# Mamba scan: GpSimd's product of a state one dBu later, log1p's products at state 3, softplus at states 8, 11 and 14

**Profiler page.** The page is one execution under the profiler, slowest core; times in us unless marked ns, Lnnn a source line. Parts: engine busy times, 40 slices in busy tenths (PEclk is TensorE's granted clock), DMA queues, the critical chain, the costliest instruction groups (busy, mean ns, idle before and its releaser), DMA issues. The chain is left out here.

```text
span 4945.2 us, 64084 instructions
## 1 busy us (share of the span) xinstructions
PE 4332.3 (88%) x18792; PEld 2735.3 (55%) x18792; DVE 3596.4 (73%) x4593; ACT 3099.7 (63%) x7020; POOL 2954.7 (60%) x2190
## 2 busy tenths in 40 slices
PE   6888888888888888777776989999999899999998
PEld 3545555555544554555554666666666366666663
DVE  4999998998999999999995655555565355555563
ACT  5666666666666666677774556666654366666553
POOL 4888888888888888888883334344332044344330
PEclk8999999999999999999997999999999999999999
DMA  4333334333333333333331000000000000000000
GB/s 150 132 130 129 129 129 137 129 132 129 130 137 130 132 129 129 130 138 140 136 139 37 0 15 1 0 1 0 1 7 17 15 1 0 0 0 0 7 0 17
DMA packets 88464, 360.94 MB, mean 73 GB/s; under 512 B 11424, under 2 KB 18496, under 8 KB 88224
## 3 DMA queue, kind: packets, MB, share of 16 engines
q1 hardware_dynamic: 88224, 358.23, 20.4%
HBM read 353.47 MB, written 4.72 MB: 72 GB/s over the span
## 5 line engine op out<-in xcount | busy, mean ns | idle before, releaser
L242 PE MATMUL banks<-st,ident 128*128 128x320 f32 (+1 forms) x4096 | 1336.2, 462 | 483.2 <-POOL st L558 265.7
L550 POOL TENSOR_TENSOR dbu<-dtx,Bb 128x640 f32<-128x640 f32 x1024 | 1554.5, 1547 | 0.1
L382 ACT ACTIVATE banks<-dt,aneg 128x320 f32<-128x320 f32 x2048 | 1000.2, 521 | 527.9 <-DVE st L474 515.7
L242 PEld LDWEIGHTS banks<-st,ident 128*128 128x128 f32 x4096 | 787.6, 203 | 975.5 <-DVE st L474 381.5
L466 DVE TENSOR_TENSOR_SCAN banks<-banks,dbu 128x641 f32<-128x641 f32 x768 | 1143.7, 1489 | 143.9 <-POOL dbu L550 81.2
L1254 POOL TENSOR_TENSOR pb_s<-pb_s,rc_s 128x512 f32<-128x512 f32 x512 | 521.4, 1039 | 789.8 <-DVE rc_s L1211 789.8
L1205 DVE TENSOR_REDUCE nmx_s<-banks 128x2 f32<-128x512 f32 x512 | 330.0, 686 | 532.5 <-PE banks L1033 532.5
L474 DVE TENSOR_TENSOR st<-banks,Cb 128x640 f32<-128x640 f32 (+1 forms) x768 | 606.7, 790 | 57.9 <-DVE banks L466 0.5
L1148 ACT ACTIVATE pb_s<-banks,nmx_s 128x256 f32<-128x256 f32 x1024 | 470.9, 472 | 249.9 <-DVE nmx_s L1205 249.9
L558 POOL TENSOR_TENSOR st<-st,Cb 128x640 f32<-128x640 f32 (+1 forms) x256 | 376.3, 1470 | 227.0 <-DVE st L466 225.5
L938 POOL TENSOR_TENSOR pb_x<-pb_x,rc_x 128x1024 f32<-128x1024 f32 x96 | 182.6, 1902 | 377.0 <-DVE rc_x L885 377.0
(11 more groups left out here) (146 smaller groups left out, 6402.8 us busy)
## 6 DMA issues: line engine op xcount, KB each, us to landing
Bb<-scratch SPq DMA_DIRECT2D x256, 640.0 KB, 3.8
Cb<-scratch SPq DMA_DIRECT2D x256, 640.0 KB, 3.8
scratch<-bcf SPq DMA_DIRECT2D x64, 40.0 KB, 3.4
hT<-in_xT SPq DMA_DIRECT2D x1, 2048.0 KB, 8.9
cwb<-in_cw SPq DMA_DIRECT2D x8, 256.0 KB
out_xT<-hT SPq DMA_DIRECT2D x8, 256.0 KB, 2.1
wi<-in_wi SPq DMA_DIRECT2D x4, 256.0 KB
weights<-in_L_qT SPq DMA_DIRECT2D x1, 512.0 KB, 3.8
```

The source lines that it names most:

```text
L242: mm = pe.matmul(PY[:, h, used(n):TOK], ident[:], STH[i % RING][:, h, used(n):TOK], start=False, stop=(i == NS - 1))
L382: e = a(DAH[i % 2][:, h, :TOK], dt[n % 2][:, h, :], ACT.Exp, scale=aneg[layer(n) % 2][:, h, i:i + 1])
L550: gp.tensor_tensor(DBUH[i % RING][:, :, :TOK], dtx[n % 2][:], bcast(Bb[i // CHUNK][:, i % CHUNK, :], 1, HALF), ALU.mult).then_inc(s["dbu"], 1)
```

**Timings so far.**

| What | Value |
|---|---|
| Time, median of three runs | 4944.16 us (4940.16 to 4946.38) |
| Profiled execution, its own time | 4947.0 us |
| Its span | 4945.2 us |
| VectorE scans (L466), mean of one | 1489 ns in PSUM, 1483 ns into `st` |
| GpSimd dBu (L550), mean of one | 1547 ns |
| ScalarE decay (L382), mean of one of two halves | 521 ns |
| VectorE busy over the span | 3596.4 us (73%) |
| GpSimd busy over the span | 2954.7 us (60%) |

**Task.**

```python
def mamba_block(x, ip_w, cw, cb, xp_w, dtp_w, dtp_b, A_log, Dp, op_w):
    xz = jnp.einsum('bsd,ed->bse', x, ip_w)
    xi, z = jnp.split(xz, 2, axis=-1)
    xi = silu(causal_conv(xi, cw) + cb)              # 4 taps, per channel
    xdbl = jnp.einsum('bse,fe->bsf', xi, xp_w)
    dt, Bm, Cm = jnp.split(xdbl, [DR_, DR_ + DS_], axis=-1)
    dt = jax.nn.softplus(jnp.einsum('bsr,er->bse', dt, dtp_w) + dtp_b)
    A = -jnp.exp(A_log)                              # 256 channels x 16 states
    dA = jnp.exp(dt[..., None] * A)
    dBu = dt[..., None] * Bm[:, :, None, :] * xi[..., None]
    def step(h, t):
        da, dbu, c = t
        h = da * h + dbu
        return (h, jnp.einsum('bes,bs->be', h, c))
    _, ys = jax.lax.scan(step, h0, ...)
    y = ys.transpose(1, 0, 2) + xi * Dp
    return jnp.einsum('bse,de->bsd', y * jax.nn.silu(z), op_w)
```

**Change tried.** GpSimd issues the C-product of its state i three dBu behind, where it was two. VectorE does the three log1p products of the next step after scan 3, where it did them after scan 9, and waits for each square by itself. ScalarE makes those squares and the lead term earlier, from state 14 of one step to state 1 of the next. GpSimd's three softplus parts stand at states 8, 11 and 14, where they stood at 11, 12 and 13.

```diff
     BY_POOL = (1, 4, 7, 10)
+    SOFTPLUS_AT = (8, 11, 14)
...
             def lead(n):
-                act.wait_ge(s["sqr"], n * NQ + NQ)
+                act.wait_ge(s["sqr"], n * NQ + 1)
...
-                    0: lambda: square(n + 2) if far else None,
-                    1: lambda: copy_z(n + 1, 0) if more else None,
+                    0: lambda: (squares(n + 1, (2,)) if more else None, square(n + 2) if far else None),
+                    1: lambda: (squares(n + 1, (3,)), copy_z(n + 1, 0)) if more else None,
                     2: lambda: copy_z(n + 1, 1) if more else None,
                     3: lambda: norm(n + 2) if far else None,
-                    4: lambda: squares(n + 1, (1,)) if more else None,
-                    5: lambda: squares(n + 1, (2,)) if more else None,
-                    6: lambda: squares(n + 1, (3,)) if more else None,
-                    7: lambda: lead(n + 1) if more else None,
                     8: lambda: silus(n + 2 if far else None, n + 1) if more else None,
...
                     14: lambda: squares(n + 2, (0,)) if far else None,
+                    15: lambda: (lead(n + 2), squares(n + 2, (1,))) if far else None,
...
                 for i in range(1, NQ):
+                    dve.wait_ge(s["sqr"], n * NQ + i + 1)
...
+                    3: lambda: log1p(n + 1) if more else None,
                     5: lambda: normed(n + 2) if far else None,
                     6: lambda: residual(n - 1) if n else None,
-                    9: lambda: log1p(n + 1) if more else None,
...
                     make_dbu(n, i)
-                    if i - 2 in BY_POOL:
-                        multiply(n, i - 2)
-                    if 11 <= i < 14 and n + 1 < STEPS:
-                        softplus(n + 1, i - 11)
+                    if i - 3 in BY_POOL:
+                        multiply(n, i - 3)
+                    if i in SOFTPLUS_AT and n + 1 < STEPS:
+                        softplus(n + 1, SOFTPLUS_AT.index(i))
```

More of the change, by code:

```diff
@@ L416, in _ @@
                 decay_of_dt(n)
-                squares(n, range(NQ if n == 0 else 1))
+                squares(n, range(NQ if n == 0 else 2))
+                lead(n)
                 if n == 0:
-                    lead(n)
                     copy_z(n, 0)
```

**Forecast.** VectorE was taken to set the mamba scan's pace. Per step, -0.6 at state 5, -0.3 at states 13 and 14, +1.7 at state 10 and +0.5 in log1p gave +1.3 us, times 64 about +83 us: 5025 us, range 4950 to 5085.

**After the run.** The edit cost 3.2% of the run time.

The changed kernel took 5103.93 us (median of 4 runs, 5098.85 to 5105.16) against 4945.09 us before (four runs as well). The ratio is 1.0321, with a 95% interval of 1.0303 to 1.0339: slower by about 159 us, or 2.5 us in each of the 64 mamba steps. The profiled spans, 5103.4 us and 4945.2 us, differ by 158.2 us.

A forecast was written before the change was run, and what follows sets the result against it.

The forecast's parts named there:

- The wait at scan 10: VectorE at state 10: a new wait of about 1.7 us a step for the decay issued after ScalarE's silu block.
- log1p beside GpSimd: State 3, with GpSimd busy beside all three log1p products on VectorE: 0.5 us added per step.
- State 5: VectorE's 0.60 us wait at state 5 goes, since log1p at state 3 now covers ScalarE's norm.
- States 13 and 14: VectorE's 0.88 us wait at state 13 goes, but most turns up again at state 14: -0.3 us net per step.
- The way to a faster kernel, 4890 us: State 14's chain finishes early; 0.60, 0.88 and 0.57 us go, silu wait only 1.2 us; chance of faster 0.22.

**Why the prediction was wrong.**

The direction was right, the size was not: 5025 us with 5085 us as the upper bound was forecast, and the kernel took 5104 us. The main cause of the slowdown is the move of VectorE's three log1p products from state 9 to state 3. Between two kernels that differ in that line alone, the time goes from 4944.96 to 5142.46 us, 197.5 us. The move costs twice: VectorE now idles 208.4 us in all ahead of scan 10 (0.5 us before), and the products last 81.4 us longer. About 125 us of other waits that went pay part of it back.

**The wait at scan 10 (forecast +1.7 us a step, measured 208.4 / 64 = 3.3 us).** The mechanism was right: log1p at state 9 had covered the block at state 8 in which ScalarE loads tables and does its silus, and the decay for scan 10 comes behind that block. When the block lost its two table loads of 1.28 us each and its silus became plain copies, the wait halved to 105.2 us and the time fell by 138.0 us. What failed is the size of this term. The forecast took the block's length from a step in which the xi matmul, which the second silu reads, was ready just in time, and so put a wait of ScalarE within the block at nothing. ScalarE now waits for that matmul 109.5 us in all against 6.8 us before, 1.6 us a step, which is the whole of what the term lacked. In a step with 3.78 us of wait at scan 10, 2.11 us are this wait and 1.67 us the block itself, as forecast.

Most of that wait is TensorE's clock. While VectorE is in log1p at state 3, TensorE has nothing to add up for 4.46 us; then four matmuls of a product sum take 2.50 us instead of 1.24 us, and the xi matmul comes behind it in TensorE's order. Within one execution of the changed kernel most steps have a granted clock near 0.5 behind the gap, a wait of 2.1 to 2.4 us for the xi matmul and mostly 3.8 to 4.0 us at scan 10. Every fourth step of the first three layers gets the clock back sooner (0.74 against 0.51 over the same 5.8 us), and there the waits are 0.78 and 2.44 us, with the same instructions in the same order. So a longer slow stretch is worth 1.3 to 1.6 us in such a step. The other explanation, that matmuls queue up behind the gap, found no support: with the output matmul done ahead of it the kernel took 5110.56 us and ScalarE waited longer still, 154.8 us (with a slow sum of 2.50 us in that kernel too). How the last 0.78 us divides between the clock, still low at first in those steps, and an earlier scan 10 stays open.

**log1p beside GpSimd (forecast +0.5 us a step, measured 81.4 / 64 = 1.3 us).** This is the second term that was mis-sized. The profile before had the clue: the first of the three products took 1.70 us and the other two 0.82 us, because only the first overlapped a GpSimd dBu. At state 3 GpSimd works on, so a second product has to wait as well (up to 1.97 us for one), and with it a dBu (up to 2.13 us for one of 1.55 us). With one input of the products moved to PSUM all three took 825 ns and the kernel 4904.59 us, 199 us less than the changed one; about 116 us of that is the products themselves, 58.5 us the wait at scan 10 and 18 us the wait at the gate, VectorE's product with silu(z). The Trainium skill, "SBUF — State Buffer", sections "Who interferes with whom" and "SBUF: two separate sides", states the rule: a VectorE instruction with two SBUF inputs contends with a GpSimd instruction that reads SBUF, and whichever started first holds the shared port for its whole length. This case's traces agree: 1.73 us against 0.825 us for one shape, and a first product that ends 0.7 us after GpSimd's dBu does.

**State 5 (forecast -0.6 us).** A wait of 0.60 us for a decay at state 5 was to go, as log1p would give ScalarE time. This was right: the waits ahead of all scans in PSUM fell from 143.9 to 19.1 us, 16 us of which is one wait at the start.

**States 13 and 14 (forecast -0.3 us net).** The waits of 0.88 us at state 13 and 0.57 us at state 14 were to shrink by 0.3 us together. This was too cautious, as nearly all of the 1.45 us went. I held that the chain from GpSimd's product of state 10 through the second dt matmul to the decay of state 14 would keep its distance to scan 10. It came nearer: the new wait ahead of scan 10 lets GpSimd catch up, so the product starts 0.15 us after that scan's end (1271.97 to 1272.12 us), where it started 0.9 us after it before. ScalarE's read of the dt matmul follows 4.2 us after the scan's end, before 6.6 us.

**The sum.** Per step -1.95 (124.8 us of 64 steps), +3.25 and +1.27 make +2.57 us, near the measured 2.5 us; the forecast was +1.3 us. The two mis-sized terms outweighed the gain that was set too low. The way to a faster kernel, 4890 us, was added up without the 0.5 us for log1p; with it the same terms give about 4920 us. It did not come either way: its gains did, its 1.2 us at scan 10 was 3.3 us.

**The rest of the change.** ScalarE's earlier squares alone left the time at 4944.96 us. GpSimd's later C-products with softplus spread over states 8, 11 and 14 save 38.5 us when log1p stands at state 3. The later products with log1p at state 9 and softplus at states 11 to 13 cost 118 us, since scan 14 then waits for the chain behind GpSimd (340.8 us of waits for decays). Whether a GpSimd order helps depends on where log1p stands, and so does the share of each part: counted from that kernel of 5063.35 us, log1p's move and the spread softplus together add only 40.6 us. That log1p's place is the main cause rests on the waits of the changed kernel, which has both marks of the move and not the waits at scan 14.

**What to carry to other kernels.**

A piece of work on the busiest engine may be what covers another engine's long block. Before moving it, list what each other engine does during that time and what VectorE would wait for next without it. Count a wait that goes early in a step as a gain only if the chain behind the next wait moves with it: with the output matmul moved forward, 34.9 us went at the gate and 44.7 us came at scan 10. And ask what a new gap does to TensorE's clock, and which engine waits for the matmuls behind the gap.

Before putting a product with two SBUF inputs beside a busy GpSimd, read the durations of single instances: two lengths for one shape show the contention, and an input in PSUM avoids it.

**What the runs showed of the hardware.**

- One shape of `scalar_tensor_tensor` (128x640, float32) had two main lengths. It took 825 ns with an input in PSUM, or with GpSimd idle, and about 1.7 us when it started beside a GpSimd dBu with both inputs in SBUF. The two engines took turns by whole instructions, and the time spent waiting is recorded as busy. The same state 3 of the changed kernel as in the table of stretches below, instruction by instruction:

```profile
1292.32 1.55 POOL L549 TENSOR_TENSOR dbu<-dtx,Bb 128x640 f32<-128x640 f32 x1
1292.82 1.73 DVE L453 SCALAR_TENSOR_TENSOR ratio<-sqr 128x640 f32<-128x640 f32 x1
1293.82 2.12 POOL L549 TENSOR_TENSOR dbu<-dtx,Bb 128x640 f32<-128x640 f32 x1
1294.65 1.97 DVE L453 SCALAR_TENSOR_TENSOR ratio<-sqr,ratio 128x640 f32<-128x640 f32 x1
1296.72 0.83 DVE L453 SCALAR_TENSOR_TENSOR ratio<-sqr,ratio 128x640 f32<-128x640 f32 x1
```

  The first product ends 0.68 us after the dBu that was running when it started, the next dBu ends 1.39 us after that product, and the second product 0.68 us after that dBu. Removing 116 us of such time brought 199 us, since TensorE and ScalarE came sooner as well.
- TensorE's granted clock fell behind the gap. These are five stretches of the changed kernel around one state 3 (us; busy of each engine; granted clock, DMA share, GB/s); the fifth is the same place in the step before:

```profile
1288.00:1293.90 5.90, 4.94 (x18) 2.89 (x16) 5.80 (x5) 4.10 (x9) 4.57 (x4) 1.00 0.28 111
1293.90:1298.30 4.40, 0.00 (x0) 0.00 (x0) 4.19 (x5) 0.97 (x2) 2.04 (x1) 0.90 0.00 0
1298.30:1303.90 5.60, 5.56 (x11) 3.60 (x12) 5.60 (x6) 2.95 (x6) 4.07 (x3) 0.50 0.62 236
1303.90:1310.00 6.10, 6.10 (x24) 4.27 (x23) 5.88 (x6) 3.78 (x6) 6.10 (x5) 0.97 0.05 9
1256.00:1260.50 4.50, 4.50 (x11) 2.97 (x10) 4.50 (x6) 1.54 (x4) 4.50 (x4) 0.57 0.63 222
```

  TensorE was idle for 4.4 us and then ran at 0.50, its lower level of 1.2 GHz, for 5.6 us, before it was back at 0.97. A gap does not always cost this much: behind gaps of 2.7 us in the kernel with the PSUM input the granted clock was 1.00 in one step (361.5 to 367 us) and 0.70 in another (1204.8 to 1210.3 us). The Trainium skill, "TensorE: Matmul & The Clock Gate", section "What's actually happening", describes the same pair of levels, with the lower one as the state of an engine that has been idle; the trace agrees.
- ScalarE's table loads took 1.28 us each, and the next instruction started right behind them (load at 1263.06, silu at 1264.35).
